# A GRU over 512 steps: GpSimd's additions moved to other places between the steps

## The chip, the core and the metric

The kernel runs on one core of a Trainium2 chip. The metric is device microseconds for one execution of the whole program. Five engines work side by side, each through its own list of instructions in order, and wait for one another by semaphores: PE (TensorE, matrix products; its weight loads are the lane PEld), DVE (VectorE), ACT (ScalarE), POOL (GpSimd) and SP (SyncE, which here only starts transfers).

## The reference

A GRU cell goes over 512 time steps for a batch of 16, with 512 channels, all in float32. Its result is projected and added to the input:

```python
Xz = einsum('btc,hc->tbh', X, Wxz) + bxz        # likewise Xr, Xh: no recurrence in them
def step(H, xs):
    Z = sigmoid(xz + H @ Whz.T + bhz)
    R = sigmoid(xr + H @ Whr.T + bhr)
    H_tilda = tanh(xh + R * H @ Whh.T + bhh)
    H_new = Z * H + (1.0 - Z) * H_tilda
    return H_new, H_new @ Whq.T + bhq
x = x + ys                                       # ys: all the second results
```

The input x is (16, 512, 512) after the drawing of the data, so there are 512 dependent steps of three 512 x 512 products each. The products of x and the output projection don't depend on one another and may be computed at any time.

## The kernel before

**Turns and steps.** The program is written as 64 turns of 8 steps. In the code `n` is the turn, `t = 8 * n` the turn's first step and `s8` (0 to 7) the step within the turn; below, "step 0" to "step 7" are these. Turns 0, 1, 62 and 63 are written out, turns 2 to 61 are a loop on POOL, DVE, ACT and SP (PE has its own loop of four steps).

**One step.** PE computes the R gate's product from the last state (`recur(R)`, 32 matmul records writing `u_bank`), then the Z gate's (`recur(Z)`, into `v_bank`), then a small product for the output, then the H product (`recur(H)`, into `u_bank`, from `reset_state`), and then a filler: products of x for a later turn, and for the output. Meanwhile DVE transposes R's result (L1052), ACT takes the sigmoid (L1014), and DVE multiplies it with the old state (L1207, in three parts: one for each of the first two quarters of the channels, the third for the last two). `recur(H)` waits for the first part when it starts, for the second after a quarter of it and for the third at its half. After that DVE transposes Z's result (L1052), ACT makes both forms of Z (L1032, L1033), DVE multiplies Z with the old state (L1234, semaphore `kept_ready`), transposes H's result, ACT takes tanh (L1040) and DVE makes the new state with four scans (L1156, `state_ready`). In steps 0 and 4 DVE first adds states together for the output product (L1067 to L1072, semaphore `ys4_ready`).

**Products of x.** For each turn x is multiplied with the three input weights by a fast scheme with seven products instead of eight, applied twice. The seven results of the inner scheme lie in `z_of`, in four rows: row 0 (`z11`), row 2 (`z21`), and rows 1 and 3 (`z12` and `z22`, which are worked on together). They are put there by ACT, or by DVE (`z22_first`, L1129, in step 0; `z12_first` in step 1; `z22_second`, L1143, in step 4; `z12_second` in step 5), and POOL then adds them up to `x_parts`, seven additions for each: `combine_11`, `combine_21` (128 x 96 elements each) and `combine_x2` (128 x 192, both rows at once). They count up the semaphores `made_11`, `made_21` and `made_x2`. Operation m of a chain waits for operation m - 1 by that semaphore. ACT copies the finished `x_parts` into the banks ahead of the steps that need them.

**What sets POOL's order.** It is written out by hand. Ahead of each addition stands a wait for a point of DVE's work in a given step: `after_state(t)` (the state that step t starts from is there), `after_sums` (L1072 of step 0 or 4 is done), `after_reset(t)` (the third part of L1207 in step t is done), `after_kept(t)` (L1234 in step t is done). POOL also makes the sums of x for the next products (`x_sum`, `x_sub_sum`). The additions of a turn's products begin in the turn after it, and the last of them run at the start of the turn after that one (index `n - 2`). DVE reads a count of `made_x2` before it overwrites `z_of` (`read_x2`): z22's first blocks when 6 of the 7 additions of the batch before are done, its second blocks when all 7 are.

All additions of `combine` are one source line, L318.

Of the kernel before, what the change touches and what calls it, by code (L numbers as in the profile page):

```python
# [34 lines left out]
def gru(nc, x_t, x_res, h0, w_x, w_h, w_q, b_gate, b_out, out):  # L35
# [6 lines left out]
    with ExitStack() as ctx:  # L42
# [227 lines left out]
        def _(pool):  # L270
# [125 lines left out]
            def turn(n, ends=True, begins=True):  # L396
                static = isinstance(n, int)
                first, second = static and n == 0, static and n == 1
                ends = ends and not first
# [3 lines left out]
                if first:  # L403
                    after_reset(t)
                    w_t3(2)
                    after_state(t + 1)
                    w_t3(3)
                    output_biases()
                    after_reset(t + 1)
                    w_sub3(V0)  # L410
                elif second:
                    after_sums(2 * n)
                    w_sub3(T1)
                    after_state(t + 1)
                    w_sub3(T4)
                elif before:
                    after_sums(2 * n)
                    combine_21(4, n - 2)
                    after_reset(t)
                    combine_x2(7, n - 2)  # L420
                    after_kept(t)
                    combine_21(5, n - 2)
                    after_state(t + 1)
                    combine_21(6, n - 2)
                    combine_21(7, n - 2)
                if ends:
                    after_state(t + 1)
                    combine_11(1, n - 1)
                if begins:
                    after_state(t + 2)  # L430
                    x_sum(1, n)
                    x_sum(2, n)
                if ends:
                    after_reset(t + 2)
                    combine_11(2, n - 1)
                    after_kept(t + 2)
                    combine_11(3, n - 1)
                if begins:
                    after_state(t + 3)
                    x_sum(4, n)  # L440
                    x_sum(3, n)
# [7 lines left out]
                if ends:  # L449
                    after_reset(t + 3)  # L450
                    combine_11(4, n - 1)
                    after_kept(t + 3)
                    combine_11(5, n - 1)
                    after_sums(2 * n + 1)
                    combine_11(6, n - 1)
                    after_reset(t + 4)
                    combine_x2(1, n - 1)
                    after_kept(t + 4)
                    combine_11(7, n - 1)
# [3 lines left out]
                if ends:  # L463
                    after_state(t + 5)
                    combine_x2(2, n - 1)
                    after_reset(t + 5)
                    combine_x2(3, n - 1)
                    after_kept(t + 5)
                    combine_21(1, n - 1)
# [3 lines left out]
                if ends:  # L473
                    after_state(t + 6)
                    combine_x2(4, n - 1)
                    after_reset(t + 6)
                    combine_x2(5, n - 1)
                    after_kept(t + 6)
                    combine_21(2, n - 1)
# [7 lines left out]
                if ends:  # L487
                    after_reset(t + 7)
                    combine_x2(6, n - 1)
                    after_kept(t + 7)  # L490
                    combine_21(3, n - 1)
# [557 lines left out]
        def _(dve):  # L1049
# [70 lines left out]
            def read_x2(k, sums):  # L1120

                if not isinstance(k, int) or k > 0:
                    dve.wait_ge(made_x2, 7 * k - 7 + sums)

            def z22_first(k):
                dve.wait_ge(p7a_done, k + 1)
                dve.wait_ge(p5a_out, k + 1)
                read_x2(k, 6)
# [3 lines left out]
            def z12_first(k):  # L1132
                dve.wait_ge(p3a_done, k + 1)
                dve.wait_ge(p5a_out, k + 1)
                read_x2(k, 6)
# [3 lines left out]
            def z22_second(k):  # L1139
                dve.wait_ge(p7d_done, k + 1)  # L1140
                dve.wait_ge(p5d_out, k + 1)
                read_x2(k, 7)
# [179 lines left out]
```

## Time and profile before

| | |
|---|---|
| time, median of 3 runs | 2112.47 us (2112.04 to 2113.69) |
| the profiled execution's own time | 2112.47 us |
| its span, first to last instruction | 2110.7 us |
| PE busy | 2086.8 us, 99% of the span |
| DVE busy | 1568.9 us, 74% |
| ACT busy | 1227.4 us, 58% |
| POOL busy | 885.7 us, 42% |
| DMA | mean 28 GB/s over the span |

The span is read from the first instruction to the last. The page lists busy time by engine, the granted TensorE clock in 40 slices, the chain of work that ended last, the costliest groups of instructions by line, and the transfers. An engine's idle time is split by what ended it. PE's matmuls overlap, so the listed time of a row of many matmuls is longer than the distance to the next row's start.

### The profile page before, as it was taken

The page shows a single profiled execution, that of the slowest core. Times are in us where ns is not written, and L with a number is a line of the kernel's source. Part 1 is how long each engine was busy: PE and PEld are TensorE (multiplying, and loading weights), DVE is VectorE, ACT ScalarE, POOL GpSimd, SP SyncE. Part 2 cuts the span into 40 slices and gives each one's busy share as a digit, 9 for nine tenths or more (in the row PEclk, how much of TensorE's full clock was granted, in tenths as well). Part 3 has the DMA queues.
Part 4 walks back from the last instruction along what each step waited for, and adds up shares of the span by engine and source line. Part 5 has one row for each costly group of instructions (what it writes and reads, how often), then busy time and mean ns, then how long its engine had stood idle before and what let it go on. Part 6 is the DMA issues. An engine that isn't in the chain of part 4 may idle for free.

```text
span 2110.7 us, 204974 instructions
## 1 busy us (share of the span) xinstructions
PE 2086.8 (99%) x88464; PEld 2066.6 (98%) x88464; DVE 1568.9 (74%) x9106; ACT 1227.4 (58%) x5994; POOL 885.7 (42%) x1830
## 2 busy tenths in 40 slices
PE   9899999999999999999999999999999999999997
PEld 7799999999999999999999999999999999999997
DVE  4777777777777777777777777777777777777776
ACT  2456656565556556665655665665656656655654
POOL 3344444444444444444444444444444444444431
PEclk9999999999999999999999999999999999999999
DMA  4000000000100100000000001000000000000000
GB/s 162 18 28 20 27 25 22 27 25 22 27 25 20 30 18 27 26 21 27 25 22 27 25 20 30 24 21 27 20 27 25 22 27 25 22 28 25 20 25 22
DMA packets 84285, 58.39 MB, mean 28 GB/s; under 512 B 9490, under 2 KB 75410, under 8 KB 83474
## 3 DMA queue, kind: packets, MB, share of 16 engines
q1 hardware_dynamic: 84240, 57.81, 9.0%
q8 instruction: 28, 0.46, 0.1%
q14 instruction: 13, 0.11, 0.0%
q10 hardware_dynamic: 4, 0.02, 0.0%
HBM read 41.01 MB, written 16.78 MB: 27 GB/s over the span
## 4 chain that ended last, share of the span: by engine, by line
PE 98%; DMA 1%; issue 1%; DVE 1%; ACT 0%; SPq 0%; DVEq 0%
PE u_bank L628 42%; PE v_bank L628 21%; PE y_bank L559 9%; PE d_bank L527 8%; PE b_bank L527 7%; PE a_bank L527 6%; PE c_bank L527 3%; DMA w_all<-in_w_x 0%; PE u_bank L544 0%; PE b_bank L544 0%; PE a_bank L544 0%; PE c_bank L544 0%; DMA out<-y_io 0%; DVE scanned L1156 0%; DVE pre_t L1052 0%
## 5 line engine op out<-in xcount | busy, mean ns | idle before, releaser
L1052 DVE STREAM_TRANSPOSE pre_t<-u_bank 128x32 f32<-128x32 f32 (+1 forms) x3072 | 455.8, 199 | 188.7 <-PE u_bank L628 146.3
L628 PE MATMUL u_bank<-wh,scanned 128*16 128x128 f32 (+1 forms) x16384 | 544.9, 273 | 10.9 <-DVE scanned L1156 6.7
L318 POOL TENSOR_TENSOR x_parts<-z_of 128x96 f32<-128x96 f32 x744 | 338.5, 458 | 506.8 <-DVE h_sums L1072 237.6
L628 PE MATMUL u_bank<-wh,reset_state 128*16 128x128 f32 (+1 forms) x16384 | 544.0, 273 | 2.5 <-DVE reset_state L1207 2.5
L628 PE MATMUL v_bank<-wh,scanned 128*16 128x128 f32 (+1 forms) x16384 | 544.5, 273 | 1.6 <-issue 1.6
L628 PEld LDWEIGHTS v_bank<-wh,scanned 128*16 128x16 f32 (+1 forms) x16384 | 457.3, 104 | 2.5 <-issue 2.4
L628 PEld LDWEIGHTS u_bank<-wh,scanned 128*16 128x16 f32 (+1 forms) x16384 | 430.3, 103 | 15.3 <-issue 7.3
L628 PEld LDWEIGHTS u_bank<-wh,reset_state 128*16 128x16 f32 (+1 forms) x16384 | 429.7, 103 | 3.3 <-issue 2.3
L1040 ACT ACTIVATE scan_on<-pre_t 128x16 f32<-128x16 f32 (+1 forms) x1536 | 238.1, 219 | 296.3 <-DVE pre_t L1052 296.3
L318 POOL TENSOR_TENSOR z_of<-z_of 128x96 f32<-128x96 f32 x558 | 255.5, 458 | 268.6 <-DVE scan_on L1234 135.6
L1014 ACT ACTIVATE r_gate<-pre_t 128x16 f32<-128x16 f32 (+1 forms) x1536 | 234.6, 215 | 157.3 <-DVE pre_t L1052 149.8
L1156 DVE TENSOR_TENSOR_SCAN scanned<-scan_by,scan_on 128x32 f32<-128x32 f32 x2048 | 300.8, 209 | 28.6
L1234 DVE TENSOR_TENSOR scan_on<-z_gate,scanned 128x64 f32<-128x64 f32 x512 | 116.3, 227 | 187.6 <-ACT z_gate L1033 178.1
L1207 DVE TENSOR_TENSOR reset_state<-r_gate,scanned 128x16 f32<-128x16 f32 (+1 forms) x1536 | 223.1, 182 | 35.8 <-ACT r_gate L1014 8.1
L1032 ACT ACTIVATE scan_by<-pre_t 128x64 f32<-128x64 f32 x512 | 136.7, 267 | 128.6 <-DVE pre_t L1052 111.7
L527 PE MATMUL d_bank<-w_sub,x_sub 128*32 128x96 f32 x5952 | 181.0, 246 | 0.0
L1052 DVE STREAM_TRANSPOSE pre_t<-v_bank 128x128 f32<-128x128 f32 x512 | 162.3, 317 | 2.2 <-PE v_bank L628 2.1
L559 PE MATMUL y_bank<-wq_sums,h_sums 128*32 128x64 f32 x6144 | 158.8, 219 | 1.2 <-issue 1.2
L527 PEld LDWEIGHTS d_bank<-w_sub,x_sub 128*32 128x32 f32 x5952 | 137.4, 110 | 4.0
L559 PEld LDWEIGHTS y_bank<-wq_sums,h_sums 128*32 128x32 f32 x6144 | 134.0, 110 | 1.5 <-issue 1.4
L527 PE MATMUL a_bank<-w_all,x_all 128*32 128x96 f32 x3968 | 128.9, 246 | 1.1 <-issue 1.1
L1033 ACT ACTIVATE z_gate<-pre_t 128x64 f32<-128x64 f32 x512 | 123.0, 240 | 0.0
(141 smaller groups left out, 2831.1 us busy)
## 6 DMA issues: line engine op xcount, KB each, us to landing
y_io<-in_x_res SPq DMA_DIRECT2D x256, 64.0 KB, 1.9
out<-y_io SPq DMA_DIRECT2D x256, 64.0 KB, 1.6
x_all<-in_x_t SPq DMA_DIRECT2D x62, 256.0 KB, 2.6
w_all<-in_w_x SPq DMA_DIRECT2D x2, 1536.0 KB, 7.5
wh<-in_w_hr SPq DMA_DIRECT2D x1, 1024.0 KB, 10.5
wh<-in_w_hz SPq DMA_DIRECT2D x1, 1024.0 KB, 13.7
wh<-in_w_hh SPq DMA_DIRECT2D x1, 1024.0 KB, 15.8
wq<-in_w_q SPq DMA_DIRECT2D x1, 1024.0 KB, 6.9
```

The costliest lines, as they stand in the source:

```text
L318: nc.gpsimd.tensor_tensor(*of, ALU.add).then_inc(made, 1)
L527: mm = nc.tensor.matmul(to[Q * j:Q * (j + 1), BLOCK * at:BLOCK * (at + 1)], of, by[:, j, :], start=False, stop=True, skip_group_check=True)
L559: mm = nc.tensor.matmul(y_bank[Q * j:Q * (j + 1), at:at + YW], of(m), w(m, j), start=False, stop=(m == half - 1), skip_group_check=True)
L628: mm = nc.tensor.matmul(gate_rows(g, par, slice(Q * j, Q * j + rows)), of, wh[g][:, m, P * j:P * (j + 1)], start=False, stop=(m == G - 1), ...
L1014: nc.scalar.activation(r_gate[:, a:b], pre_t[R][:, a:b, mine], ACT.Sigmoid).then_inc(r_ready[h], 1)
L1032: nc.scalar.activation(z_not, pre_t[Z][:, :, mine], ACT.Sigmoid, scale=-1.0)
L1033: nc.scalar.activation(z_gate[:], pre_t[Z][:, :, mine], ACT.Sigmoid).then_inc(z_ready, 1)
L1040: nc.scalar.activation(cand[:, a:b], pre_t[H][:, a:b, mine], ACT.Tanh).then_inc(cand_ready[h], 1)
L1052: nc.vector.transpose(flat(pre_t[g][:, a:b]), gate_part(g, par, a, b)).then_inc(done, 1)
L1156: mm = nc.vector.tensor_tensor_scan(scanned[:, par, m, (1 + s) * B:(2 + s) * B, :].rearrange("p b k -> p (b k)"), scan_by[:, m].rearrange( ...
L1207: nc.vector.tensor_tensor(reset_state[:, a:b, B:2 * B], r_gate[:, a:b], old[:, a:b], ALU.mult).then_inc(reset_ready[h], 1)
L1234: nc.vector.tensor_tensor(kept, z_gate[:], old, ALU.mult).then_inc(kept_ready, 1)
```

## The change

POOL's additions are put in another order and behind other waits; none is added or removed. Of the additions that finish a batch in the turn after next, `combine_x2(6)` and `combine_x2(7)` now stand directly behind one another after the sums of step 0. Before, `combine_x2(6)` ran after the reset of step 7, `combine_x2(7)` after the reset of step 0, and a `combine_21` after the sums. `combine_21(3)` and `(4)` go to step 0 behind the reset and the kept product, and the three additions that stood behind the state of step 1 become two there, one behind the reset and one behind the kept product of step 1. `x_sum(2)` goes behind the reset of step 2. In step 4 two additions stand behind the sums instead of one, and one of 96 columns takes the place of one of 192 behind the reset. On DVE `z22_first` and `z12_first` now ask for all 7 additions of `made_x2` instead of 6, and `z22_second` asks for none.

```diff
@@ turn of POOL
                 elif before:
                     after_sums(2 * n)
+                    combine_x2(6, n - 2)
+                    combine_x2(7, n - 2)
+                    after_reset(t)
+                    combine_21(3, n - 2)
+                    after_kept(t)
                     combine_21(4, n - 2)
-                    after_reset(t)
-                    combine_x2(7, n - 2)
-                    after_kept(t)
+                    after_state(t + 1)
                     combine_21(5, n - 2)
-                    after_state(t + 1)
                     combine_21(6, n - 2)
+                    after_reset(t + 1)
                     combine_21(7, n - 2)
                 if ends:
-                    after_state(t + 1)
+                    after_kept(t + 1)
                     combine_11(1, n - 1)
                 if begins:
                     after_state(t + 2)
                     x_sum(1, n)
+                    after_reset(t + 2)
                     x_sum(2, n)
-                if ends:
-                    after_reset(t + 2)
-                    combine_11(2, n - 1)
-                    after_kept(t + 2)
-                    combine_11(3, n - 1)
-                if begins:
                     after_state(t + 3)
                     x_sum(4, n)
                     x_sum(3, n)
...
                 if ends:
                     after_reset(t + 3)
+                    combine_11(2, n - 1)
+                    after_kept(t + 3)
+                    combine_11(3, n - 1)
+                    after_sums(2 * n + 1)
                     combine_11(4, n - 1)
-                    after_kept(t + 3)
                     combine_11(5, n - 1)
-                    after_sums(2 * n + 1)
+                    after_reset(t + 4)
                     combine_11(6, n - 1)
-                    after_reset(t + 4)
-                    combine_x2(1, n - 1)
                     after_kept(t + 4)
                     combine_11(7, n - 1)
...
                 if ends:
                     after_state(t + 5)
+                    combine_x2(1, n - 1)
+                    after_reset(t + 5)
                     combine_x2(2, n - 1)
-                    after_reset(t + 5)
-                    combine_x2(3, n - 1)
-                    after_kept(t + 5)
-                    combine_21(1, n - 1)
...
                     after_state(t + 6)
+                    combine_x2(3, n - 1)
+                    after_reset(t + 6)
                     combine_x2(4, n - 1)
-                    after_reset(t + 6)
-                    combine_x2(5, n - 1)
                     after_kept(t + 6)
-                    combine_21(2, n - 1)
+                    combine_21(1, n - 1)
...
                     after_reset(t + 7)
-                    combine_x2(6, n - 1)
+                    combine_x2(5, n - 1)
                     after_kept(t + 7)
-                    combine_21(3, n - 1)
+                    combine_21(2, n - 1)
@@ DVE
-            def read_x2(k, sums):
-
+            def read_x2(k):
                 if not isinstance(k, int) or k > 0:
-                    dve.wait_ge(made_x2, 7 * k - 7 + sums)
+                    dve.wait_ge(made_x2, 7 * k)
...
-                read_x2(k, 6)
+                read_x2(k)
                 nc.vector.tensor_tensor(z_place(3, 0, 3), a_bank[:, 0:n_first], p5_first[:], ALU.add
                                         ).then_inc(z22a_out, 1)
...
-                read_x2(k, 6)
+                read_x2(k)
                 nc.vector.tensor_tensor(z_place(1, 0, 3), c_bank[:, 0:n_first], p5_first[:], ALU.add
                                         ).then_inc(z12a_out, 1)
...
                 dve.wait_ge(p5d_out, k + 1)
-                read_x2(k, 7)
                 nc.vector.tensor_tensor(z_place(3, 3, 7), d_bank[:, 0:n_second], p5_second[:], ALU.add
                                         ).then_inc(z22d_out, 1)
```

The first place is POOL's list at the start of a turn of the loop (`ys4_ready` is the sums' semaphore, `reset_ready2` that of the third part of L1207, `v_put1` that of a copy by ACT that was done long before). Before:

```order
L314 ISA [waits ys4_ready]
L318 TENSOR_TENSOR x_parts<-z_of 128x96 [waits made_21]
L369 ISA
L314 REGISTER_ALU [waits reset_ready2]
L318 TENSOR_TENSOR x_parts<-z_of 128x2x96 [waits made_x2]
L314 REGISTER_ALU [waits kept_ready]
L318 TENSOR_TENSOR z_of<-z_of 128x96 [waits made_21]
```

The same place in the changed kernel:

```order
L360 ISA [waits ys4_ready]
L314 ISA [waits v_put1]
L318 TENSOR_TENSOR x_parts<-z_of 128x2x96 [waits made_x2]
L314 REGISTER_ALU
L318 TENSOR_TENSOR x_parts<-z_of 128x2x96 [waits made_x2]
L369 ISA
L314 REGISTER_ALU [waits reset_ready2]
L318 TENSOR_TENSOR z_of<-z_of 128x96 [waits made_21]
```

Where one addition of 96 columns stood between the sums and the reset, there are now two of 2 x 96, and one more instruction with a wait ahead of the first.

The second place is POOL's list around the sums of step 4. Before:

```order
L366 REGISTER_ALU
L314 REGISTER_ALU [waits v_put1,ys4_ready]
L318 TENSOR_TENSOR x_parts<-z_of 128x96 [waits made_11]
L369 REGISTER_ALU
L318 TENSOR_TENSOR x_parts<-z_of 128x2x96 [waits v_put0,z22a_out,made_x2,z12a_out,reset_ready2]
```

And changed:

```order
L366 REGISTER_ALU
L314 REGISTER_ALU [waits ys4_ready]
L318 TENSOR_TENSOR x_parts<-z_of 128x96 [waits made_11]
L314 REGISTER_ALU
L318 TENSOR_TENSOR z_of<-z_of 128x96 [waits made_11]
L369 REGISTER_ALU
L314 REGISTER_ALU [waits v_put1,reset_ready2]
L318 TENSOR_TENSOR x_parts<-z_of 128x96 [waits made_11]
```

A second addition of 96 columns now stands ahead of the reset, and the one behind it is of 96 columns instead of 2 x 96. The lists of PE, ACT and SP hold the same instructions in the same order, and so does DVE's except for the counts that it waits for.

## Rows read from the trace of the kernel before

**Rows 1.** The page: the span, and the chain that ended last by engine.
```profile
span 2110.7 us, 204974 instructions
...
PE 98%; DMA 1%; issue 1%; DVE 1%; ACT 0%; SPq 0%; DVEq 0%
```

**Rows 2.** Waits of PE: waiter <- released by: us in total, times, longest.
```profile
PE u_bank L628 <- DVE scanned L1156: 6.7, 10, 0.9
...
PE u_bank L628 <- DVE reset_state L1207: 2.5, 2, 2.2
```

**Rows 3.** One turn: window: length, then busy us (count) of PE, PEld, DVE, ACT, POOL.
```profile
1012.00:1044.17 32.17, 32.17 (x1396) 32.10 (x1385) 24.23 (x143) 19.26 (x95) 13.93 (x29) 1.00 0.08 24
```

**Rows 4.** Timeline of one step 0: start us, length us, engine, line, count.
```profile
1012.03 1.06 PE L628 MATMUL u_bank<-wh,scanned 128*16 128x128 f32 x32
...
1012.98 0.23 DVE L1072 TENSOR_TENSOR h_sums<-scanned,h_sums 128x64 f32<-128x64 f32 x1
...
1013.39 0.39 POOL L318 TENSOR_TENSOR x_parts<-z_of 128x96 f32<-128x96 f32 x1 [2.04 <-DVE h_sums L1072]
...
1014.00 1.06 PE L628 MATMUL u_bank<-wh,reset_state 128*16 128x128 f32 x32
1014.03 0.32 DVE L1052 STREAM_TRANSPOSE pre_t<-v_bank 128x128 f32<-128x128 f32 x1
...
1014.27 0.42 DVE L1129 TENSOR_TENSOR z_of<-a_bank,p_first 128x288 f32<-128x288 f32 x1
...
1014.82 0.23 DVE L1234 TENSOR_TENSOR scan_on<-z_gate,scanned 128x64 f32<-128x64 f32 x1
...
1015.13 0.45 DVE L1052 STREAM_TRANSPOSE pre_t<-u_bank 128x32 f32<-128x32 f32 x3
...
1015.63 0.59 DVE L1156 TENSOR_TENSOR_SCAN scanned<-scan_by,scan_on 128x32 f32<-128x32 f32 x4
...
1016.03 0.30 PE L628 MATMUL u_bank<-wh,scanned 128*32 128x128 f32 x4
```

**Rows 5.** Timeline of DVE, short stretches: first multiplication and first scan of that step.
```profile
1013.66 0.17 DVE L1207 TENSOR_TENSOR reset_state<-r_gate,scanned 128x16 f32<-128x16 f32 x1
...
1015.63 0.23 DVE L1156 TENSOR_TENSOR_SCAN scanned<-scan_by,scan_on 128x32 f32<-128x32 f32 x1
```

**Rows 6.** Timeline of POOL, steps 1 and 2 of that turn.
```profile
1016.47 1.21 POOL L318 TENSOR_TENSOR x_parts<-z_of 128x96 f32<-128x96 f32 x3 [0.88 <-DVE scanned L1156]
1020.38 0.46 POOL L282 TENSOR_TENSOR x_all<-x_all 128x128 f32<-128x128 f32 x1 [2.70 <-DVE scanned L1156]
1020.92 0.46 POOL L285 TENSOR_TENSOR x_all<-x_all 128x128 f32<-128x128 f32 x1
```

**Rows 7.** POOL's group of 2 x 96 columns: busy us, mean ns of one.
```profile
L318 POOL TENSOR_TENSOR x_parts<-z_of 128x192 f32<-128x192 f32 x248 | 148.0, 597 | 95.8 <-DVE reset_state L1207 95.0 <-DVE scanned L1156 0.8
```

**Rows 8.** Timeline of the first steps, short stretches of DVE and POOL.
```profile
11.39 1.76 DVE L1243 TENSOR_TENSOR w_all<-w_all 128x1536 f32<-128x1536 f32 x1 [11.39 <-DMA w_all<-in_w_x]
11.43 2.58 POOL L376 TENSOR_TENSOR w_all<-w_all 128x384 f32<-128x384 f32 x1 [1.67 <-DMA w_all<-in_w_x]
...
52.37 1.25 POOL L382 TENSOR_TENSOR w_sub<-w_all 128x384 f32<-128x384 f32 x1 [2.85 <-DVE h_sums L1072]
53.39 0.26 DVE L1207 TENSOR_TENSOR reset_state<-r_gate,scanned 128x16 f32<-128x16 f32 x1
53.66 0.18 DVE L1207 TENSOR_TENSOR reset_state<-r_gate,scanned 128x32 f32<-128x32 f32 x1
...
75.28 0.22 DVE L1234 TENSOR_TENSOR scan_on<-z_gate,scanned 128x64 f32<-128x64 f32 x1
75.42 0.21 DVE L1052 STREAM_TRANSPOSE pre_t<-u_bank 128x32 f32<-128x32 f32 x1
```

**Rows 9.** Timeline near the end, H product that starts on its wait.
```profile
2059.61 0.17 DVE L1207 TENSOR_TENSOR reset_state<-r_gate,scanned 128x16 f32<-128x16 f32 x1
2059.84 0.30 PE L628 MATMUL u_bank<-wh,reset_state 128*16 128x128 f32 x4
```

## The prediction

> **What bounds the kernel now.** I read the page first. Its chain of work that ended last is 98% PE over a span of 2110.7 us [rows 1]. The list of waits says how much PE stands still for the recurrence: 6.7 us for the scans and 2.5 us for `reset_state`, twelve times in all [rows 2]. One turn of the loop read as a window confirms it: 32.17 us long, PE busy 32.17 us of them at granted clock 1.00, that is 2.4 GHz, while POOL works 13.93 us [rows 3]. So in the steady turns PE never waits, and its instructions alone set the pace. Two things follow. No order of POOL's work can gain more than those 9.2 us, nearly all of them in the first and last turns, where little changes; and the question is only whether the new order makes PE wait somewhere.
>
> For that I read the timeline of one step, since all steps keep the same beat. In step 0, PE starts R at 1012.03 and H at 1014.00 and the next R at 1016.03. DVE's first multiplication (L1207) runs from 1013.66 to 1013.83, and PE could have started H about 0.06 us behind it, as it does near the end, where the first part ends at 2059.78 and H starts at 2059.84 [rows 4, 5, 9]. So the first part has 1014.00 - 1013.83 - 0.06 = 0.11 us to spare. The first scan ends at 1015.86, and with 0.06 us the next R had 1016.03 - 1015.92 = 0.11 us to spare as well [rows 4, 5]. A delay of DVE above a tenth of a microsecond reaches PE.
>
> **What of POOL's work can delay DVE.** The first steps show the two engines holding each other up. DVE's L1243 starts at 11.39 and takes 1.76; a POOL addition that starts at 11.43 is listed with 2.58 us, where one of the same shape (128 x 384) takes at most 1.25 at 52.37; it ends 0.86 behind L1243, so it had been held back almost until that ended. The other way round, POOL's L382 runs from 52.37 to 53.62. DVE's first part of L1207 starts at 53.39 inside it and takes 0.26 us instead of 0.17, ending at 53.65, which is 0.03 us behind POOL's end [rows 5, 8]. So it was let in 0.14 us before POOL's record ends, and held until then. L1207 reads two operands from SBUF, as POOL's additions do.
>
> In the step above, POOL's addition of 96 columns runs from 1013.39 to 1013.78; less 0.14 that is 1013.64, and the multiplication starts at 1013.66, unharmed [rows 4, 5]. The slot between the sums and the reset just holds one addition of 96.
>
> The Trainium skill (SBUF — State Buffer, section Who interferes with whom) has a rule for this: a VectorE instruction with both inputs in SBUF contends with a GpSimd instruction that reads SBUF, the second to issue blocks fully, and issue order decides. It goes further than the rows in one point, that the pair is held for the whole instruction; by the rows, DVE comes in 0.14 us before POOL's record ends. What the whole instruction would make of the time is the third rival.
>
> **The change, part by part.** By the steps of the turn:
>
> Step 0, the main term. The first of the two additions of 2 x 96 waits for the sums, which end at 1013.21; before, POOL started 0.18 us later, with one instruction between [rows 4]. Now there is another instruction with a wait ahead. Step 1 of before has such a pair: the scans end at 1016.22 (1015.63 + 0.59), POOL starts at 1016.47, 0.25 us later [rows 4, 6]. I take 0.26, so it starts at 1013.47 (bounds 1013.39 and 1013.50). It takes 0.60 us [rows 7] and ends at 1014.07. The multiplication, ready at 1013.66, is held and its first part ends 0.03 behind, at 1014.10. PE starts H at 1014.16 instead of 1014.00: 0.16 us lost. With the bounds of the start it is 0.08 to 0.19.
>
> The third part of L1207. POOL's second addition depends on the first and starts 0.08 us behind its end, as the additions at 1020.38 (to 1020.84) and 1020.92 do [rows 6]: at 1014.15. In the startup row the third part of the multiplication starts at 53.66, 0.04 us behind POOL's end [rows 8], that is, here at 1014.11. DVE is ahead by 0.04 us, so I let DVE go first; POOL then ends its second addition at about 1014.75. If POOL wins this race the cost is another, the first rival.
>
> `z22_first`. It now waits for all seven additions, and stands on DVE's list ahead of L1234, the H transposes and the scans. It starts at 1014.80 instead of 1014.27, and with 0.42 us ends at 1015.22. DVE overlaps neighbours by some 0.05, so L1234 starts at 1015.17 instead of 1014.82, and the transposes 0.14 later, as at 75.28 and 75.42 [rows 8]: 1015.31. They would be at 1015.13 + 0.16 = 1015.29 for the late H anyway. From transposes to the first scan's end it is 1015.86 - 1015.13 = 0.73: 1016.04, with 0.06 it is 1016.10, and PE, late by 0.16, comes to R at 1016.19. Hidden, with 0.09 to spare.
>
> Step 4: the addition of 96 columns behind the sums is where it was; a second starts 0.08 behind it. At worst it holds the third part of L1207 until 0.14 before its own end. Put into the step above it would run from 1013.86 to 1014.25, the third part would end by about 1014.30, and PE needs it at the half of H, 1014.00 + 0.44 = 1014.44. No cost, between 0 and 0.03 us. Steps 1, 2, 3, 5, 6 and 7: behind the reset there was room for an addition of 0.60 and behind the kept product for one of 96 columns [rows 4, 6], and nothing longer is put there; step 1 loses a row of three additions that ended 0.03 us inside the first multiplication, without harm. Nothing gained, nothing lost. ACT reads `x_parts` in steps 1, 3, 5 and 7 as before, always a step or so after the last addition that it needs. The waits dropped from `z22_second` and the smaller addition behind the reset of step 4 lie beside a PE that didn't wait: 0.
>
> The sum: 60 turns of the loop (2 to 61) x 0.16 = 9.6 us; the two written-out turns behind them, with fewer instructions ahead of POOL's first addition but less filler on PE, 0.2 each. Together 10.0 us. The profiled execution took 2112.47 us, the median of the runs too, so the forecast is 2122.5 us. Its own range, by the bounds of POOL's start, is 2117.5 to 2125.
>
> **The rivals.**
>
> POOL wins the race. It starts its second addition before the third part of L1207 is under way; 0.04 us separates them, and I know the order from one startup row. Then that part, and with it all that DVE has queued, is held until 1014.75 and ends at about 1014.80; with 0.06 it is 0.42 late for the half of H. The transposes of Z, both forms of Z on ACT and L1234 follow the same 0.4 to 0.5 us later, within what PE has lost already. 60 x 0.42 + 0.8 = 26 us: 2138.5 us.
>
> The multiplication isn't held, the rival on the other side. In the step above POOL's record overlaps it by 0.12 us and nothing moves [rows 4, 5]; perhaps the long startup operation held it for a reason that doesn't hold for 2 x 96. Then only `z22_first` counts: transposes at 1015.31, scan's first part at 1016.04, R at 1016.10 instead of 1016.03. 60 x 0.06 = 3.6 us: 2116.1, which is no change by the 0.2% (4.2 us) that a measurement of this kernel can tell from none. It decides as long as the first multiplication in step 0 still ends near 1013.83.
>
> Held for the whole instruction. The mechanism: the multiplication starts only when POOL's record ends, 1014.07, and takes 0.17; H starts at 1014.30, 0.30 late. 60 x 0.30 + 0.4 = 18.4 us: 2130.9. The page named above would have it so; the row at 53.39, ending 0.03 behind POOL, speaks against it.
>
> Faster: only if PE's 9.2 us of waits at the ends shrink; 3%.
>
> **How the numbers follow.** Forecast 55%, POOL wins 22%, not held 13%, whole instruction 4%, faster 3%, anything else slower 3%. The predicted time is 2122.5. The range leaves out the case that isn't held, the faster one and a few per cent above: 2117 to 2141. Slower by over 0.2%: 55 + 22 + 4 + 3 = 84%, less 2 for a forecast that comes out small, 82%; within 0.2%: 15%; faster: 3%.
>
> **What would show it.** In the loop's turns: POOL's first addition of step 0 starting 0.26 us behind the sums; the first part of L1207 listed with some 0.4 us instead of 0.17; PE's H starting 2.13 instead of 1.97 us behind R in step 0; a turn of 32.33 instead of 32.17 us; `z22_first` starting 0.5 us later with no wait of PE behind it. PE's waits for `reset_state` should rise by about 10 us in 60 more waits, those for the scans hardly. The forecast falls if the third part of L1207 is the long one (then the first rival), if the first part is as short as before (then the second), or if a step other than step 0 gets longer.

## The result and the profile after

The changed kernel takes 2148.6 us (median of 4 runs, 2148.4 to 2150.09) against 2112.26 us of the kernel before: a ratio of 1.0174, 95% interval 1.0155 to 1.0192. The profiled execution's span is 2147.8 us. It is slower by 36.3 us. The prediction said 2122.5 us and a range from 2117 to 2141. The sign is right and so is step 0 as the first place of the loss, but step 4 was forecast to cost nothing; the loss is over three and a half times the forecast's 10 us, and the time lies outside the range.

The page of the changed kernel, its span, busy times and chain (the granted clock stays at 9 tenths or more in all slices). What was L628, L527, L1207, L1129, L1143 and L1234 is L625, L524, L1202, L1125, L1138 and L1229 here:

```profile
span 2147.8 us, 205094 instructions
...
PE 2119.5 (99%) x88464; PEld 2061.7 (96%) x88464; DVE 1581.4 (74%) x9106; ACT 1226.8 (57%) x5994; POOL 886.3 (41%) x1830
...
PE 86%; DVE 6%; POOL 3%; issue 2%; ACT 1%; DMA 1%; POOLq 1%; DVEq 0%; SPq 0%
```

PE is still listed as busy for 99%, and its busy time has even risen by 32.7 us (2119.5 against 2086.8) with the same 88464 instructions. The chain tells more: PE's share fell from 98% [rows 1] to 86%, and DVE and POOL have come into it with 6% and 3%. The lane of the weight loads (PEld) shows more, as its records are shorter and cover less of a gap behind them (a load of the recurrence is listed with 0.10 us on average, a matmul with 0.27): it is busy for 2061.7 us of 2147.8, that is 96%, where it was 98% before. Its list of waits (waiter, line, what it waited for: us in total, times, longest) names the place:

```profile
PEld a_bank L524 <- DVE z_of L1125: 21.2, 61, 0.4
PEld d_bank L524 <- DVE z_of L1138: 15.2, 62, 0.3
```

There are 61 and 62 waits, about one in each turn, for `z22_first` (L1125) and `z22_second` (L1138). In the kernel before neither stood in PE's list, nor in that of its weight loads, and neither is a wait for the recurrence. The list names the places but not their prices. That its two rows add up to 36.4 us, about what was lost, is chance: by step it says 0.35 and 0.25 us a turn, where the steps below lost 0.45 and 0.17, and the late start of H isn't in it.

One turn as a window (length, then busy us of PE, PEld, DVE, ACT and POOL), to set beside the turn of 32.17 us before [rows 3]:

```profile
1029.56:1062.35 32.79, 32.72 (x1396) 32.02 (x1387) 24.44 (x143) 19.26 (x95) 13.93 (x29) 1.00 0.08 24
```

A turn is 0.61 to 0.62 us longer, and 60 of them make 37 us, the whole loss of the profiled execution; the first two and the last two turns together differ by less than 1 us from before. The distances between the starts of PE's R products in the trace, means over turns 2 to 61, say in which steps (us):

| kernel | step 0 | step 1 | step 2 | step 3 | step 4 | step 5 | step 6 | step 7 | turn |
|---|---|---|---|---|---|---|---|---|---|
| before | 4.00 | 3.89 | 3.95 | 4.00 | 4.00 | 4.06 | 4.12 | 4.17 | 32.18 |
| changed | 4.45 | 3.89 | 3.95 | 4.00 | 4.17 | 4.06 | 4.12 | 4.16 | 32.79 |

The loss lies in steps 0 and 4 alone, with 0.45 and 0.17 us. The timeline of a step 0 of the changed kernel (start us, length us, engine, line, count), to set beside [rows 4]; R starts at 1029.56:

```profile
1029.56 1.06 PE L625 MATMUL u_bank<-wh,scanned 128*16 128x128 f32 x32
...
1030.50 0.23 DVE L1069 TENSOR_TENSOR h_sums<-scanned,h_sums 128x64 f32<-128x64 f32 x1
...
1031.01 1.27 POOL L318 TENSOR_TENSOR x_parts<-z_of 128x192 f32<-128x192 f32 x2 [2.13 <-DVE h_sums L1069]
1031.18 0.64 DVE L1202 TENSOR_TENSOR reset_state<-r_gate,scanned 128x16 f32<-128x16 f32 x3
...
1031.69 1.07 PE L625 MATMUL u_bank<-wh,reset_state 128*16 128x128 f32 x32
1031.74 0.30 DVE L1049 STREAM_TRANSPOSE pre_t<-v_bank 128x128 f32<-128x128 f32 x1
...
1032.31 0.46 DVE L1125 TENSOR_TENSOR z_of<-a_bank,p_first 128x288 f32<-128x288 f32 x1 [0.27 <-POOL x_parts L318]
...
1032.83 0.54 PE L524 MATMUL a_bank<-w_all,x_all 128*32 128x96 f32 x16
...
1034.01 0.51 PE L625 MATMUL u_bank<-wh,scanned 128*32 128x128 f32 x12
```

Down to H all is as predicted. POOL's first addition starts 0.28 us behind the sums (0.26 forecast), the multiplications take 0.64 instead of 0.43 us, H starts 2.13 us behind R (2.13 forecast, 1.97 before), and `z22_first` starts 2.75 us behind R (2.77 forecast), freed by POOL. Then the filler: its first product into `a_bank` starts 1.14 us behind H, where before it was 0.88, from H at 1014.00 [rows 4] to this row of the same view:

```profile
1014.88 0.52 PE L527 MATMUL a_bank<-w_all,x_all 128*32 128x96 f32 x16
```

In the changed kernel it stands 0.06 us behind the end of `z22_first`, 1032.77. The filler into `a_bank` overwrites what `z22_first` reads and waits for it: `pe.wait_ge(z22a_out, k)` in `batch_goes_on`. Behind R it starts at 3.27 us instead of 2.85, 0.42 late, and its row takes 0.54 us instead of 0.52; the two make 0.44 of the 0.45 us.

Short stretches of that step: POOL's two additions, and the first and the third part of the multiplication:

```profile
1031.01 0.60 POOL L318 TENSOR_TENSOR x_parts<-z_of 128x192 f32<-128x192 f32 x1 [2.13 <-DVE h_sums L1069]
...
1031.68 0.60 POOL L318 TENSOR_TENSOR x_parts<-z_of 128x192 f32<-128x192 f32 x1
...
1031.18 0.46 DVE L1202 TENSOR_TENSOR reset_state<-r_gate,scanned 128x16 f32<-128x16 f32 x1
...
1031.64 0.18 DVE L1202 TENSOR_TENSOR reset_state<-r_gate,scanned 128x32 f32<-128x32 f32 x1
```

The first part is listed with 0.46 us instead of 0.17, the third with its ordinary 0.18. So DVE, starting its third part at 1031.64, was ahead of POOL's second addition at 1031.68, and the first rival (POOL wins the race) didn't happen in step 0. In step 4 it did. In the kernel before, with R at 1027.87 in a step 4, `z22_second` and the filler behind it stood like this:

```profile
1030.11 0.52 DVE L1143 TENSOR_TENSOR z_of<-d_bank,p_second 128x384 f32<-128x384 f32 x1
...
1030.71 0.68 PE L527 MATMUL d_bank<-w_sub,x_sub 128*32 128x96 f32 x24
```

`z22_second` ended 0.08 us ahead of the filler that overwrites `d_bank`; less the 0.06 that PE needs behind such an end, 0.02 us of slack. The timeline of step 4 of the changed kernel, in the same turn as above, R at 1045.85, with the third part on its own at 1047.71:

```profile
1047.20 0.39 POOL L318 TENSOR_TENSOR x_parts<-z_of 128x96 f32<-128x96 f32 x1 [1.80 <-DVE h_sums L1069]
...
1047.67 0.39 POOL L318 TENSOR_TENSOR z_of<-z_of 128x96 f32<-128x96 f32 x1
1047.82 1.06 PE L625 MATMUL u_bank<-wh,reset_state 128*16 128x128 f32 x32
1048.03 0.30 DVE L1049 STREAM_TRANSPOSE pre_t<-v_bank 128x128 f32<-128x128 f32 x1
...
1048.27 0.51 DVE L1138 TENSOR_TENSOR z_of<-d_bank,p_second 128x384 f32<-128x384 f32 x1
...
1048.84 0.70 PE L524 MATMUL d_bank<-w_sub,x_sub 128*32 128x96 f32 x24
...
1047.71 0.40 DVE L1202 TENSOR_TENSOR reset_state<-r_gate,scanned 128x32 f32<-128x32 f32 x1
```

POOL's second addition starts 0.04 us ahead of the third multiplication, which is held to 1048.11, 0.05 behind POOL's end. H isn't late for it (1.97 us behind R). But the transposes of Z and `z22_second` behind it are, by 0.2 us; `z22_second` ends at 1048.78, and the filler that overwrites `d_bank` starts 0.06 later, 2.99 us behind R instead of 2.84, with 0.70 us instead of 0.68: 0.17 us.

### The profile page after: what moved, and what is told of

Read it like the earlier page. It is cut to its first block, busy times and chain, and to the rows that moved or that the text cites. A ratio compares the mean times of both kernels' runs of the same rounds, so it can differ in the third digit from the quotient of the medians.

```text
span 2147.8 us, 205094 instructions
## 1 busy us (share of the span) xinstructions
PE 2119.5 (99%) x88464; PEld 2061.7 (96%) x88464; DVE 1581.4 (74%) x9106; ACT 1226.8 (57%) x5994; POOL 886.3 (41%) x1830
## 4 chain that ended last, share of the span: by engine, by line
PE 86%; DVE 6%; POOL 3%; issue 2%; ACT 1%; DMA 1%; POOLq 1%; DVEq 0%; SPq 0%
PE u_bank L625 37%; PE v_bank L625 18%; PE y_bank L556 9%; PE a_bank L524 6%; PE d_bank L524 6%; PE b_bank L524 5%; POOL x_parts L318 3%; PE c_bank L524 3%; DVE scanned L1151 2%; DVE z_of L1125 1%; DVE pre_t L1049 1%; ACT scan_on L1037 1%; DVE h_sums L1067 1%; DVE h_sums L1069 1%; DVE h_sums L1064 1%
## 5 line engine op out<-in xcount | busy, mean ns | idle before, releaser
L625 PE MATMUL u_bank<-wh,scanned 128*16 128x128 f32 (+1 forms) x16384 | 542.5, 273 | 9.8 <-DVE scanned L1151 6.4
L625 PE MATMUL u_bank<-wh,reset_state 128*16 128x128 f32 (+1 forms) x16384 | 542.9, 273 | 2.5 <-DVE reset_state L1202 2.5
L625 PE MATMUL v_bank<-wh,scanned 128*16 128x128 f32 (+1 forms) x16384 | 542.4, 273 | 1.9 <-issue 1.9
L625 PEld LDWEIGHTS v_bank<-wh,scanned 128*16 128x16 f32 (+1 forms) x16384 | 455.1, 104 | 2.7 <-issue 2.6
L625 PEld LDWEIGHTS u_bank<-wh,scanned 128*16 128x16 f32 (+1 forms) x16384 | 427.9, 103 | 13.8 <-issue 6.4
L625 PEld LDWEIGHTS u_bank<-wh,reset_state 128*16 128x16 f32 (+1 forms) x16384 | 424.3, 103 | 12.7 <-issue 2.3
L1202 DVE TENSOR_TENSOR reset_state<-r_gate,scanned 128x16 f32<-128x16 f32 (+1 forms) x1536 | 248.8, 200 | 36.2 <-ACT r_gate L1011 8.6
L1229 DVE TENSOR_TENSOR scan_on<-z_gate,scanned 128x64 f32<-128x64 f32 x512 | 115.8, 226 | 179.9 <-ACT z_gate L1030 178.1
L524 PE MATMUL d_bank<-w_sub,x_sub 128*32 128x96 f32 x5952 | 181.2, 247 | 0.0
L524 PEld LDWEIGHTS d_bank<-w_sub,x_sub 128*32 128x32 f32 x5952 | 135.8, 110 | 15.2 <-DVE z_of L1138 15.2
L524 PE MATMUL a_bank<-w_all,x_all 128*32 128x96 f32 x3968 | 129.3, 247 | 4.9 <-issue 0.8
```

What stands on the lines that cost most here:

```text
L524: mm = nc.tensor.matmul(to[Q * j:Q * (j + 1), BLOCK * at:BLOCK * (at + 1)], of, by[:, j, :], start=False, stop=True, skip_group_check=True)
L625: mm = nc.tensor.matmul(gate_rows(g, par, slice(Q * j, Q * j + rows)), of, wh[g][:, m, P * j:P * (j + 1)], start=False, stop=(m == G - 1), ...
L1202: nc.vector.tensor_tensor(reset_state[:, a:b, B:2 * B], r_gate[:, a:b], old[:, a:b], ALU.mult).then_inc(reset_ready[h], 1)
L1229: nc.vector.tensor_tensor(kept, z_gate[:], old, ALU.mult).then_inc(kept_ready, 1)
```

## The experiments

The theory after the result is that three things lose time, each on its own. (a) In step 0 H is late by 0.16 us, because the first multiplication is held while POOL reads. (b) In step 0 the filler waits for `z22_first`, which waits for seven additions; this reaches further than (a) and hides it within itself: 0.45 in all. (c) In step 4 the filler waits for `z22_second`, late through the held third multiplication: 0.17. The rivals are named at each run. The columns of steps are mean distances between the starts of R, as above. All kernels compute the whole of the reference, except that of e8_half.

| run | kernel | median us | kernel before, same chip | step 0 | step 4 |
|---|---|---|---|---|---|
| e1_filler | changed, filler of step 0 turned round | 2131.44 | 2110.98 | 4.17 | 4.17 |
| e2_six | changed, `z22_first` asks for 6 | 2131.06 | 2110.98 | 4.17 | 4.17 |
| e3_step4 | changed, one addition in step 4 | 2139.28 | 2110.98 | 4.45 | 4.00 |
| e4_seven | before, `z22_first` asks for 7 | 2145.84 | 2110.98 | 4.54 | 4.00 |
| e5_both | e2 and e3 together | 2121.51 | 2111.58 | 4.16 | 4.00 |
| e6_reads | before, one more addition on POOL | 2120.17 | 2111.58 | 4.15 | 4.00 |
| e7_writes | before, one more memset on POOL | 2111.35 | 2111.58 | 4.00 | 4.00 |
| e8_half | e5, first addition of 96 columns | 2112.24 | 2111.58 | 4.00 | 4.00 |
| e9_fillers | changed, both fillers turned | 2121.88 | 2111.48 | 4.17 | 4.00 |
| e10_seven_filler | e4, filler of step 0 turned | 2122.78 | 2111.48 | 4.13 | 4.00 |

**The filler of step 0 turned round (e1_filler).**

```diff
-                    pe.wait_ge(z22a_out, k)
-                    x_products(a_bank, 4, FIRST).then_inc(p4a_done, 1)
                     pe.wait_ge(b_put_d, k)
                     x_products(d_bank, 6, SECOND, (0, 1))
                     pe.wait_ge(w_sub3_made, 5)
                     x_products(d_bank, 6, SECOND, (2, 3)).then_inc(p6d_done, 1)
+                    pe.wait_ge(z22a_out, k)
+                    x_products(a_bank, 4, FIRST).then_inc(p4a_done, 1)
```

> The changed kernel with PE's filler of step 0 turned round: the products into d_bank first, then those into a_bank, which wait for z22_first. Everything is still computed. Theory (the filler of step 0 waits for z22_first's end, and that wait hides the late H inside it): in step 0 only the late H of 0.16 us is left of 0.45, so the turn is 32.79 - 0.29 = 32.50 us and the time 2148.6 - 60 x 0.29 = 2131 us. Rival (DVE's late scans hold the next R, the filler doesn't matter): the turn stays 32.79 us and the time 2148.6.

Measured: 2131.44 us, ratio to the kernel before 1.0098 (1.0078 to 1.0118). PEld's list of waits has lost the first of its two rows and kept the second:

```profile
PEld d_bank L524 <- DVE z_of L1138: 15.0, 62, 0.3
```

So DVE and POOL do just as before this edit, `z22_first` included, and the loss of step 0 falls from 0.45 to 0.17. The late scans don't hold R. So (b) is shown, and it is the wait of the filler.

**`z22_first` asks for six (e2_six).**

```diff
-            def read_x2(k):
+            def read_x2(k, sums=7):
                 if not isinstance(k, int) or k > 0:
-                    dve.wait_ge(made_x2, 7 * k)
+                    dve.wait_ge(made_x2, 7 * k - 7 + sums)
...
-                read_x2(k)
+                read_x2(k, 6)
                 nc.vector.tensor_tensor(z_place(3, 0, 3), a_bank[:, 0:n_first], p5_first[:], ALU.add
```

> The changed kernel, but z22_first asks for 6 of the 7 additions as it did before the change. Theory: z22_first no longer waits for POOL's second addition, it follows the transposes of Z, starts about 2.43 us behind R instead of 2.76 and ends by 2.88, ahead of what PE, late by 0.16, needs; step 0 costs 0.16 instead of 0.45, time 2131 us. Rival (z22_first is late because the multiplications ahead of it are late, not because of its count): 2148.6, within 2.

Measured: 2131.06 us, 1.0092 (1.0073 to 1.0111). In its timeline R starts at 1021.88, and:

```profile
1024.31 0.41 DVE L1125 TENSOR_TENSOR z_of<-a_bank,p_first 128x288 f32<-128x288 f32 x1
...
1024.90 0.51 PE L524 MATMUL a_bank<-w_all,x_all 128*32 128x96 f32 x16
```

`z22_first` starts 2.43 us behind R, the number expected, and the filler 3.02, which is 0.88 behind H at 1024.02, its ordinary distance. The multiplications ahead of it are held as before, so the cause of (b) is the count and not they.

**One addition behind the sums of step 4 (e3_step4).**

```diff
                     after_reset(t + 2)
                     x_sum(2, n)
+                if ends:
+                    after_kept(t + 2)
+                    combine_11(2, n - 1)
...
                     after_reset(t + 3)
-                    combine_11(2, n - 1)
-                    after_kept(t + 3)
                     combine_11(3, n - 1)
-                    after_sums(2 * n + 1)
+                    after_kept(t + 3)
                     combine_11(4, n - 1)
+                    after_sums(2 * n + 1)
                     combine_11(5, n - 1)
                     after_reset(t + 4)
```

> The changed kernel with one addition behind the sums of step 4 instead of two: combine_11(2) goes behind the kept product of step 2, (3) and (4) to the reset and kept product of step 3, (5) alone behind the sums. Theory: the second addition there holds the third multiplication, that makes z22_second late and PE's filler waits for it; without it step 4 is back from 4.17 to 4.00 us, time 2148.6 - 60 x 0.17 = 2138.3 us. Rival (step 4 is longer for another reason, such as ACT's copies at new times): no change, 2148.6.

Measured: 2139.28 us, 1.013 (1.0112 to 1.0149). Step 4 is back at 4.00 us and step 0 stays at 4.45. The edit also moves three other additions of the chain one place earlier, and no step but step 4 changed by more than 0.01 us. So (c) comes from the second addition in that place.

**The seven alone, in the kernel before (e4_seven).**

```diff
-                read_x2(k, 6)
+                read_x2(k, 7)
                 nc.vector.tensor_tensor(z_place(3, 0, 3), a_bank[:, 0:n_first], p5_first[:], ALU.add
```

> The kernel before, with one number changed: z22_first asks for all 7 additions of made_x2 instead of 6, while POOL's order stays as it was, so the seventh still runs behind the reset of step 0 (2.22 to 2.82 us behind R). No multiplication is held here. Theory: z22_first starts at 2.86 and ends at 3.29, PE's filler starts at 3.35 instead of 2.84: 0.51 us in each of 60 turns, 2112.3 + 31 = 2143 us. Rival (the wait alone is hidden as the prediction had it, only the held multiplications cost): within 2 us of 2112.3.

Measured: 2145.84 us, 1.0161 (1.0143 to 1.018): one number, on an engine that is busy for 74% of the time, costs 35 us. The timeline of its step 0, R at 1027.55:

```profile
1029.17 0.44 DVE L1207 TENSOR_TENSOR reset_state<-r_gate,scanned 128x16 f32<-128x16 f32 x3
1029.52 1.06 PE L628 MATMUL u_bank<-wh,reset_state 128*16 128x128 f32 x32
1029.77 0.60 POOL L318 TENSOR_TENSOR x_parts<-z_of 128x192 f32<-128x192 f32 x1 [0.48 <-DVE reset_state L1207]
1030.40 0.46 DVE L1129 TENSOR_TENSOR z_of<-a_bank,p_first 128x288 f32<-128x288 f32 x1 [0.53 <-POOL x_parts L318]
...
1030.91 0.54 PE L527 MATMUL a_bank<-w_all,x_all 128*32 128x96 f32 x16 [0.34 <-DVE z_of L1129]
```

The multiplications and H are on time; POOL's addition, DVE and PE follow one another 0.03 and 0.05 us apart. The step took 0.54 us more where 0.51 was expected. The filler itself starts 3.36 us behind R, where 3.35 was expected: `z22_first` starts 0.01 us earlier and is listed with 0.46 us, not 0.43. Most of the rest is the filler's row, which takes 0.54 us when it starts on its wait and 0.52 otherwise; the expectation hadn't counted that.

**Both mends (e5_both).** The edits of e2_six and e3_step4 together.

> The changed kernel with both mends at once: z22_first asks for 6 additions, and one addition behind the sums of step 4 instead of two. Theory: the losses are separate and add up; what is left is the late H in step 0, held behind the addition of 2 x 96: 60 x 0.16 to 0.18 us over the kernel before, 2111 + 10 = 2121 us. Rival (the two losses cover each other in part): 2125 us or more.

Measured: 2121.51 us, 1.0049 (1.0034 to 1.0064), where 2121 was expected. What is left is (a), 0.16 in step 0, 9.9 us over the kernel before on the same chip. It is also what the prediction took for the whole effect.

**What holds the multiplication (e6_reads, e7_writes).** Both put one more instruction on POOL into the kernel before, in step 0 of the turns from 2 on; in the turns neither changes a wait of anybody. At the start both also set the tile `spare_in` to zero on POOL.

```diff
                     combine_21(4, n - 2)
+                    nc.gpsimd.tensor_tensor(spare[:, 0:192], spare_in[:], spare_in[:], ALU.add)
                     after_reset(t)
```

> The kernel before with one more addition on POOL in step 0 of the turns from 2 on, directly behind the addition that follows the sums: 192 columns, read from and written to tiles that nobody else uses. It takes about 0.6 us, from 1.72 to 2.31 us behind R. Theory (a multiplication of DVE with two operands in SBUF is held while POOL reads SBUF): the second or third part of L1207 ends near 2.35, z22_first near 2.95, PE's filler is 0.17 to 0.21 us late: 2111 + 60 x 0.19 = 2122 us. Rival (DVE was late for a semaphore or a dependence of the real additions): 2111.

```diff
                     combine_21(4, n - 2)
+                    nc.gpsimd.memset(spare[:, 0:600], 0.0)
                     after_reset(t)
```

> As the run with the additional addition, but with a memset of 600 columns in its place, which takes as long (some 0.6 us by the 128 x 512 memset's 0.525) and reads nothing from SBUF. Theory (it is the read that both share): DVE isn't held, 2111 us. Rival (POOL and DVE hold each other up whatever POOL does): as that run, near 2122 us.

Measured: 2120.17 us, 1.0037 (1.0024 to 1.0049), with the addition, and 2111.35 us, 0.9996 (0.9987 to 1.0006), with the memset. The timeline with the addition, R at 1016.40:

```profile
1018.03 0.72 DVE L1211 TENSOR_TENSOR reset_state<-r_gate,scanned 128x16 f32<-128x16 f32 x3
1018.11 0.51 POOL L421 TENSOR_TENSOR spare<-spare_in 128x192 f32<-128x192 f32 x1
...
1018.13 0.62 DVE L1211 TENSOR_TENSOR reset_state<-r_gate,scanned 128x16 f32<-128x16 f32 x2
```

and with the memset:

```profile
1015.38 0.44 DVE L1211 TENSOR_TENSOR reset_state<-r_gate,scanned 128x16 f32<-128x16 f32 x3
1015.44 0.60 POOL L421 MEMSET spare<- 128x600 f32 x1
```

The memset lies across the same multiplications, for longer, and they take their ordinary 0.44 us. The addition shares no tile with anybody and is waited for by nobody, and yet the three take 0.72. The row at 1018.13 is of the second and third part; the second waits in place until POOL is through. So it is no dependence and no semaphore: an addition that reads SBUF holds the multiplication, and a memset, which reads nothing, doesn't. (That reading is the difference that counts, and not adding, is argued; no run has an instruction of POOL that reads and doesn't add.) This bears out the rule of the Trainium skill (SBUF — State Buffer, section Who interferes with whom) that a GpSimd instruction which only writes doesn't contend with a VectorE instruction of two SBUF inputs.

H starts on time in e6_reads, 1.97 us behind R, as its first part was through. The time is lost behind that: H waits for the second part after its first quarter, and `z22_first` ends 2.91 us behind R instead of 2.66, so that the filler starts at 2.97 instead of 2.84. Step 0 loses 0.15 us where 0.17 to 0.21 was expected: the addition took 0.51 us and not 0.60, and `z22_first` was ready earlier than the 2.95 of the expectation. The expected 2122 us lies just above the interval (2116.6 to 2121.9).

**How long the hold lasts (e8_half).** This is e5_both with `combine_x2(6)` on the first of its two rows only. The sixth addition of the other row is left out, so part of the result is wrong, and `x_parts` is set to zero once at the start.

```diff
+                if half:
+                    of = tuple(v[:, 0] for v in of)
                 nc.gpsimd.tensor_tensor(*of, ALU.add).then_inc(made, 1)
...
-                combine(op, made_x2, lambda b: z[:, :, PLACE[b], :], lambda i, l: part(i, l, None, 1), k)
+                combine(op, made_x2, lambda b: z[:, :, PLACE[b], :], lambda i, l: part(i, l, None, 1), k, op == 6)
```

> The changed kernel with both mends, and combine_x2(6) done on one of its two rows only, 96 columns instead of 2 x 96; the other row's sixth addition is left out, so half of that result is missing. Theory (the hold lasts until 0.14 us before the end of POOL's addition): it runs from 1.45 to 1.84 us behind R, the first multiplication is let in at 1.70 instead of 1.62, ends at 1.88, and H starts at 1.97 as in the kernel before: 2111 us. Rival (any overlap makes H late, or POOL's second addition, now from 1.92, catches the third part): 2115 to 2122 us.

Measured: 2112.24 us, 1.0006 (0.9996 to 1.0016), step 0 back at 4.00. A step 0 with R at 1046.45:

```profile
1047.91 0.39 POOL L320 TENSOR_TENSOR x_parts<-z_of 128x96 f32<-128x96 f32 x1 [2.13 <-DVE h_sums L1077]
...
1048.08 0.26 DVE L1210 TENSOR_TENSOR reset_state<-r_gate,scanned 128x16 f32<-128x16 f32 x1
...
1048.42 1.06 PE L633 MATMUL u_bank<-wh,reset_state 128*16 128x128 f32 x32
```

The first multiplication is still held, with 0.26 us instead of 0.17, and ends 0.04 us behind POOL's addition. But that is 1.89 us behind R, within its slack, and H starts at 1.97. So an overlap alone costs nothing; what costs is how long POOL's instruction runs on behind the point at which the multiplication is ready.

**Both fillers turned (e9_fillers).** The edit of e1_filler, and in step 4:

```diff
                         if c == 0:
-                            with pe.If_ne(batch, 1):
-                                batch_ends(k - 1)
-                        batch_begins(c, k)
+                            batch_begins(c, k)
+                            with pe.If_ne(batch, 1):
+                                batch_ends(k - 1)
+                        else:
+                            batch_begins(c, k)
```

> The changed kernel, POOL and DVE untouched, with PE's filler turned round in step 0 and in step 4 (in step 4 the products into a_bank now come ahead of those into d_bank that wait for z22_second). Theory: in step 4 nothing but that wait costs anything, H isn't late there, so step 4 is back to 4.00 us from 4.17; with step 0 at 4.17 the time is that of the kernel with both mends, 2121.5 us. Rival (the late z22_second delays the scans too, and the next R with them): 2125 to 2131 us.

Measured: 2121.88 us, 1.0046 (1.003 to 1.0063). DVE still ends `z22_second` at the same late time, 2.93 us behind R, and step 4 is 4.00 us. This and e5_both reach the same time by two ways, one on POOL and DVE, the other on PE alone.

**The seven, with the filler turned (e10_seven_filler).** The edit of e1_filler in e4_seven.

> The kernel before with z22_first asking for all 7 additions and the filler of step 0 turned round. In the run with the 7 alone z22_first ended 3.31 us behind R, the first scan 4.08 and step 0 took 4.54. Theory: the filler no longer waits, and the next to be late is the scan: 4.08 + 0.06 = 4.14 instead of 4.00, so 0.14 us a turn, 2111.6 + 60 x 0.14 = 2120 us. Rival (a wait of DVE that long is hidden once the filler is turned): 2111.6; rival (the scan was late through more than z22_first and stays as it was with 4.54): 2144.

Measured: 2122.78 us, 1.0048 (1.0031 to 1.0065). Step 0 is 4.13 where 4.14 was expected; step 1 is 3.92 instead of 3.89, so the late scan still tells a little one step further. That is 1.5 of the 2.8 us above the expected 2120; the rest lies within the interval (2118 to 2125). Here the prediction's own chain (`z22_first`, L1234, transposes, scans, next R) is what ends last, with the longer delay of this kernel. From the end of `z22_first` to that of the first scan it takes 0.77 us, where the prediction had 0.82.

No run was faster than the kernel before: its steady turn is all PE's instructions, and the best of the others come up to it.

## Why the prediction was wrong

**The step that failed** is the one on `z22_first`: "Hidden, with 0.09 to spare." It followed DVE's list behind `z22_first` (L1234, transposes, scans, the next R) and never asked who else waits for it. PE's filler does, in the first instruction behind H. Its slack was to be had from the timeline of that step: `z22_first` ran from 1014.27 to 1014.69 [rows 4], with 0.06 that is 1014.75, and PE's product into `a_bank` came at 1014.88 (the row above), so there were 0.13 us of slack. The forecast itself put the end of `z22_first` at 1015.22; with 0.06 and against 1014.88 that is 0.40 late. Measured, `z22_first` ends 3.21 us behind R where the forecast has 3.19 (it starts 0.02 earlier and is 0.04 longer), and the filler's row is 0.02 longer: 0.44 of the 0.45. All inputs of the right answer but these 0.04 were there, and one consumer was left out. It made the forecast too low by 0.45 - 0.16 = 0.29 us a turn, some 17 of the 26 us that are missing (e1_filler and e2_six each give back 17 by their medians, and 16 when each is set against the kernel before on its own chip).

**Step 4** failed in the same way. "At worst it holds the third part" was what happened, to within 0.01 us (ends 2.26 us behind R, forecast 2.27), and "No cost" was wrong: the prediction checked H and not the filler that waits for `z22_second`, which had 0.02 us of slack. That made 0.17 us a turn, 10 us. The statement that the other steps neither gain nor lose holds to 0.01 us.

**The main term** was right: start of POOL's addition, the hold that ends 0.14 us before POOL's record does, H at 2.13. e5_both isolates it: 9.9 us over the kernel before, 10.0 forecast for it.

**The rivals.** That POOL wins the race didn't happen in step 0, where DVE was 0.04 us ahead of it, but did in step 4, where POOL was 0.04 ahead. That the multiplication isn't held is excluded by the first part's 0.46 us. That it is held for the whole of POOL's instruction is excluded too: POOL's first addition ends at 1031.61, and the first part ends at 1031.64, as its neighbour did at 53.65 behind 53.62 [rows 8]. None of the rivals named a wait of PE's filler. That the upper end of the range, 2141 us, comes within 8 us of the time is luck: it was set by the price of the first rival, which has H wait for the third part of L1207, and in the changed kernel H didn't.

**The signs in the profile.** Named rightly: POOL's start, the length of the first part, H at 2.13. Wrong were a turn of 32.33 (it is 32.79), `z22_first` "with no wait of PE behind it", and PE's waits for `reset_state` rising by 10 us. That list still says 2.5 us in the changed kernel, although H is late in 60 turns: a gap of 0.16 us between PE's rows is covered by the modelled length of the product ahead, so it counts as busy. It is seen in the starts of rows, and in PE's busy time going up with the same instructions.

## What to carry to other kernels

When an instruction on an engine moves later, go through its semaphore's waiters on every engine, not only through what is queued behind it; here the nearest was the next writer of the bank that the instruction reads. For each, write down its slack from two starts of the same view before the change. Where an engine is full and has two pieces of work that may run in either order, putting the one that must wait second buys slack: in the changed kernel it gave back 16 to 17 us in step 0 and 10 in step 4, and the other steps kept their lengths to 0.01 us. The kernel before was not run with its fillers turned, so that it would cost nothing there is not shown.

## What the runs showed of the hardware

An addition of POOL with both operands in SBUF holds DVE's multiplication with two operands in SBUF, also where they share no tile, and a memset of 0.60 us doesn't (2120.17 against 2111.35 us). DVE's `z22_first`, which reads one operand from a bank of PE's results and one from SBUF, isn't held either: in the kernel before it runs from 1014.27 to 1014.69 [rows 4] inside this addition of POOL, which started ahead of it.

```profile
1014.25 0.60 POOL L318 TENSOR_TENSOR x_parts<-z_of 128x192 f32<-128x192 f32 x1 [0.47 <-DVE reset_state L1207]
```

The one that starts first wins with a lead of only 0.02 to 0.04 us: POOL at 1018.11 against the part at 1018.13, POOL at 1047.67 against 1047.71, DVE at 1031.64 against 1031.68. The held part (0.17 to 0.19 us when it isn't held) ends 0.03 to 0.05 us behind POOL's instruction. An addition of DVE of 288 columns that starts straight from a wait for POOL is listed with 0.46 us instead of 0.42, also where no instruction of POOL runs beside it (e4_seven); why, the runs don't tell.
